# Joint mask addends made in place by GpSimd, and token routing in two groups, in a gated attention and mixture-of-experts kernel

## What was changed

GpSimd spreads the padding masks of batches 1 to 3 over all partitions, scales them, and keeps the differences from batch to batch. Before each batch it adds the difference in place to the four mask tiles (`joint_mask`), when TensorE has read them for the batch before; from batch 1 on TensorE makes the mask with one matmul. The inverse roots of both norms move from VectorE to GpSimd, in other instructions of the same method. Routing takes two groups of 8 tiles instead of three. VectorE's coefficients take one operation less.

```diff
...
+        turns = [r_last[:, at:at + S // 2].bitcast(BF16) for at in (0, S // 2, 2 * M + ROW)]
+        pads8 = before_hi[:, 3, 0:(B - 1) * S // 4].bitcast(U8).rearrange("p (b t) -> p b t", b=B - 1)
...
-        GROUPS = ((0, 2 * KT), (2 * KT, 3 * KT), (3 * KT, NT))
+        GROUPS = ((0, 2 * KT), (2 * KT, NT))
+        HOMES = ((0, 2 * KT), (2 * KT, 3 * KT), (3 * KT, NT))
...
+            pool.dma_start(pads8[:, :, :].rearrange("p b t -> p (b t)"),
+                           mask_bt[1:B, :].rearrange("b t -> (b t)").partition_broadcast(P)).then_inc(s_p8, 16)
...
+            def inverse_root(norm, a, z, to):
+                v, y, t = veps[:, norm, a:z], guess[:, norm, a:z], tmp[:, norm, a:z]
+                link(pool.tensor_scalar(v, mv[:, norm, a:z, 1], EPS, None, ALU.add))
+                link(pool.tensor_scalar(y.bitcast(I32), v.bitcast(I32), -0.5, float(RSQRT_MAGIC), ALU.mult, ALU.add))
+                for n in range(3):
+                    link(pool.tensor_tensor(t, y, y, ALU.mult))
+                    link(pool.tensor_tensor(t, t, v, ALU.mult))
+                    link(pool.tensor_scalar(t, t, -0.5, 1.5, ALU.mult, ALU.add))
+                    link(pool.tensor_tensor(y if n < 2 else to, y, t, ALU.mult))
+            def score_scales(a, z):
+                inverse_root(0, a, z, guess[:, 0, a:z])
+                link(pool.tensor_scalar(nesc[:, a:z], guess[:, 0, a:z], -scale, None, ALU.mult))
+                pool.tensor_scalar(esc[:, a:z], guess[:, 0, a:z], scale, None, ALU.mult).then_inc(s_esc, 1)
+            def joint_mask(b, k):
+                pool.wait_ge(s_sc, KT * (b - 1) + k + 1)
+                pool.tensor_tensor(mask_s[:, k, :], mask_s[:, k, :], turns[b - 1], ALU.add).then_inc(s_both, 1)
+            pool.wait_ge(s_p8, 16)
+            for b in range(1, B):
+                last = pool.tensor_scalar(turns[b - 1], pads8[:, b - 1, :], MASKED, None, ALU.mult)
+            link(last)
+            for b in range(B - 1, 1, -1):
+                link(pool.tensor_tensor(turns[b - 1], turns[b - 1], turns[b - 2], ALU.subtract))
+            pool.wait_ge(s_sd, 1)
+            score_scales(0, KT)
+            for k in range(KT):
+                joint_mask(1, k)
+            pool.wait_ge(s_st, 1)
+            score_scales(KT, 2 * KT)
             pool.wait_ge(s_wi[0], 32)
             for c in range(DC):
                 last = pool.tensor_copy(wi_hi[:, 0, c, :], wi_sb[:, 0, c, :])
             last.then_inc(s_hi[0], 1)
-            pool.wait_ge(s_esc, 2)
-            split_low(pool, 0)
+            pool.wait_ge(s_sd, 2)
+            score_scales(2 * KT, NT)
+            pool.wait_ge(s_tg, 1)
+            for c, by in enumerate((-1.0, -root)):
+                last = pool.tensor_scalar(mean2[:, c, :], mv[:, 0, :, 0], mean_add[:, 0:1], by, ALU.add, ALU.mult)
+            last.then_inc(s_m2, 1)
+            for k in range(KT):
+                low_quarter(pool, 0, k)
+                pool.wait_ge(s_both, KT)
+                joint_mask(2, k)
             for b in range(1, B):
                 pool.wait_ge(s_x1, KT * (b - 1))
                 low_quarter(pool, b, 0)
@@ -421,6 +475,20 @@
                 low_quarter(pool, b, 2)
                 pool.wait_ge(s_x1, KT * (b - 1) + 2)
                 low_quarter(pool, b, 3)
+                if b == 1:
+                    pool.wait_ge(s_both, 2 * KT)
+                    for k in range(KT):
+                        joint_mask(3, k)
...
+            pool.wait_ge(s_sq, NT)
+            inverse_root(1, 0, NT, rstd[:, :])
+            pool.tensor_tensor(extra[:, :, 2 * TOP_K + 1], mean2[:, 0, :], rstd[:, :], ALU.mult)
+            pool.tensor_copy(extra[:, :, 2 * TOP_K], rstd[:, :])
+            pool.wait_ge(s_tp, B + 1)
+            link(pool.tensor_tensor(gap[:, :], top[:, :, 0], top[:, :, 1], ALU.subtract))
+            pool.tensor_tensor(gap[:, :], gap[:, :], rstd[:, :], ALU.mult).then_inc(s_gap, 1)
+            pool.tensor_copy(extra[:, :, TOP_K:2 * TOP_K], index[:, :, 0:TOP_K]).then_inc(s_norm, 1)
...
+                else:
+                    pe.wait_ge(s_both, i - KT + 1)
                 if i >= 2:
                     pe.wait_ge(s_t2, i - 1)
-                pe.matmul(ps_mask[i % 2][:, :], ident_h[:, :], mask_s[:, k, :], start=True, stop=False)
-                pe.matmul(ps_mask[i % 2][:, :], batch_sel[:, b, :], mask_b[:, :], start=False, stop=True)\
-                  .then_inc(s_sc, 1)
+                last = pe.matmul(ps_mask[i % 2][:, :], ident_h[:, :], mask_s[:, k, :], start=True, stop=b > 0)
+                if b == 0:
+                    last = pe.matmul(ps_mask[i % 2][:, :], batch_sel[:, b, :], mask_b[:, :], start=False, stop=True)
+                last.then_inc(s_sc, 1)
...
                 if i == NT - 5:
                     count(0)
-                if i == NT - 2:
-                    count(1)
             route(NT - 1)
             place(0)
-            place(1)
             warm(bank[3], 4)
-            count(2)
+            count(1)
...
+                dve.wait_ge(s_esc, min(b, 2) + 1)
                 dve.tensor_tensor(ebi[:, i:i + 1], smax[:, i:i + 1], nesc[:, i:i + 1], ALU.mult).then_inc(s_eb, 1)
...
             for i in range(KT):
                 last = first_stats(i)
-            link(last)
-            score_scales(0, KT)
-            dve.wait_ge(s_esc, 1)
+            last.then_inc(s_sd, 1)
+            dve.wait_ge(s_sd, 1)
             for k in range(KT):
                 attend(0, k)
             for i in range(2 * KT, NT):
                 last = first_stats(i)
-            link(last)
+            last.then_inc(s_sd, 1)
+            dve.wait_ge(s_sd, 2)
             dve.wait_ge(s_st, 1)
-            score_scales(KT, NT)
-            dve.wait_ge(s_esc, 2)
             dve.wait_ge(s_tg, 1)
-            for c, by in enumerate((-1.0, -root)):
-                step(dve.tensor_scalar(mean2[:, c, :], mv[:, 0, :, 0], mean_add[:, 0:1], by, ALU.add, ALU.mult))
             dve.wait_ge(s_cm, 1)
...
-                onehots(0, i)
-            top2(*GROUPS[1])
+                onehots(i)
+            top2(2 * KT, 3 * KT)
+            top2(3 * KT, NT - 1)
+            top2(NT - 1, NT)
             choose(*GROUPS[1])
             low_quarter(dve, 4, 2)
             low_quarter(dve, 4, 3)
-            locate(1)
...
-            dve.wait_ge(s_sq, NT)
-            at = step(guessed(1, 0, NT))
-            for n, i in enumerate(range(*GROUPS[1])):
-                if n >= 3:
-                    onehots(1, i)
-                    continue
-                onehot_lane(1, i, 0)
-                need(at)
-                at = step(squared(1, 0, NT))
-                onehot_column(1, i, 0)
-                need(at)
-                at = step(error(1, 0, NT))
-                onehot_lane(1, i, 1)
-                need(at)
-                at = step(better(1, 0, NT, rstd[:, :] if n == 2 else None))
-                onehot_column(1, i, 1).then_inc(s_oh, 1)
-            norm_at = at
-            top2(NT - KT, NT - 1)
-            top2(NT - 1, NT)
-            choose(*GROUPS[2])
...
-            gap_at = step(dve.tensor_tensor(gap[:, :], top[:, :, 0], top[:, :, 1], ALU.subtract))
-            step(dve.tensor_copy(extra[:, :, TOP_K:2 * TOP_K], index[:, :, 0:TOP_K]))
-            need(norm_at)
-            dve.tensor_tensor(extra[:, :, 2 * TOP_K + 1], mean2[:, 0, :], rstd[:, :], ALU.mult)
-            dve.tensor_copy(extra[:, :, 2 * TOP_K], rstd[:, :]).then_inc(s_norm, 1)
-            need(gap_at)
-            dve.tensor_tensor(gap[:, :], gap[:, :], rstd[:, :], ALU.mult).then_inc(s_gap, 1)
-
-
-            a, z = GROUPS[2]
-            dve.wait_ge(s_rank, 3)
+            a, z = GROUPS[1]
+            dve.wait_ge(s_rank, 2)
...
```

More of the change, by code:

```diff
@@ L135, in gated_attention_moe @@
         mask_s = r_y[:, 0:KT * S // 2].bitcast(BF16).rearrange("p (k t) -> p k t", k=KT)
+        r_last = region[:, ROW_BUFS * ROW + 6 * D:]
+        turns = [r_last[:, at:at + S // 2].bitcast(BF16) for at in (0, S // 2, 2 * M + ROW)]
+        pads8 = before_hi[:, 3, 0:(B - 1) * S // 4].bitcast(U8).rearrange("p (b t) -> p b t", b=B - 1)
         zero_rows = region[:, ROW_BUFS * ROW + 6 * D + 2 * M:ROW_BUFS * ROW + 6 * D + 2 * M + ROW]
@@ L178, in gated_attention_moe, with onehot @@
         wslot = sb("wslot", [P, TILES])
-        GROUPS = ((0, 2 * KT), (2 * KT, 3 * KT), (3 * KT, NT))
+        GROUPS = ((0, 2 * KT), (2 * KT, NT))
+        HOMES = ((0, 2 * KT), (2 * KT, 3 * KT), (3 * KT, NT))
         r_onehots = (region[:, ROW_BUFS * ROW:ROW_BUFS * ROW + 4 * S], onehots_2, r_y[:, 0:TOP_K * KT * P])
-        def onehot(g, which, i, c):
-            a, z = GROUPS[g]
-            t = r_onehots[g].bitcast(F16)
+        def onehot(which, i, c):
+            home = max(0, i // KT - 1)
+            a, z = HOMES[home]
+            t = r_onehots[home].bitcast(F16)
             at = (which * (z - a) * TOP_K + (i - a) * TOP_K + c) * P
@@ L217, in gated_attention_moe @@
         s_ms = sem("mask_addends_made")
```

(36 more changed lines are left out.)

## The computation

```python
# x (4, 512, 512), ctx (4, 512, 128), mask_st (512, 512) and mask_bt (4, 512) boolean
q, k = ctx @ Wq.T + bq, ctx @ Wk.T + bk
scores = (q @ k.T) * 128 ** -0.5 * layernorm(x)
scores = where(mask_st[None] | mask_bt[:, None, :], -inf, scores)
x = x + tanh(g_attn) * softmax(scores)               # (4, 512, 512)
n = layernorm(x).reshape(2048, 512)                  # mixture of 8 experts, 2 for each token
top, idx = top_k(n @ w_gate, 2); w = softmax(top)
y = sum over the two of w * ((silu(n @ wi_0[e]) * (n @ wi_1[e])) @ wo[e])
out = x + tanh(g_ffn) * y
```

## The kernel as it stood

| | |
|---|---|
| time, median of 3 runs | 312.96 us (311.88 to 314.04) |
| profiled execution, own time | 314.8 us |
| its span | 313.0 us |
| TensorE, VectorE, ScalarE, GpSimd busy | 89%, 70%, 57%, 43% |
| chain of waits by engine | TensorE 76%, VectorE 12%, DMA 3%, ScalarE 3% |
| slot rows ready, first gather issued | 104.9 us, 105.2 us |

### One profiled run, no edit

How to read it: one execution, slowest core, us unless ns; L and a number is a source line. 1 busy time by engine, 2 the same in 40 slices (tenths; PEclk the granted TensorE clock), 3 DMA queues, 4 the chain that set the end, 5 groups by cost and what they waited for, 6 DMA issues and landing times.

```text
span 313.0 us, 5522 instructions
## 1 busy us (share of the span) xinstructions
PE 279.9 (89%) x1341; PEld 205.2 (66%) x1341; DVE 219.0 (70%) x637; ACT 178.3 (57%) x389; POOL 135.1 (43%) x129
## 2 busy tenths in 40 slices
PE   7778779999775769999999999999999999999970
PEld 3232235756673247888888888888888888888740
DVE  0869999889979895676676766767667667676520
ACT  2693678985558244466465564664655646556530
POOL 8102754340000441546545555465464554634431
PEclk9995799976955599999999999999999999999996
DMA  5999987566972341464564764744655555565310
GB/s 177 356 364 348 348 272 270 197 208 228 328 285 103 69 129 49 70 127 80 104 112 87 133 98 102 121 90 102 110 100 109 92 111 93 94 128 67 39 24 0
DMA packets 31822, 46.36 MB, mean 148 GB/s; under 512 B 5868, under 2 KB 16880, under 8 KB 31792
## 3 DMA queue, kind: packets, MB, share of 16 engines
q0 software_dynamic: 9008, 19.32, 32.4%
q1 hardware_dynamic: 19760, 26.54, 25.1%
q10 hardware_dynamic: 3024, 0.15, 0.5%
HBM read 28.62 MB, written 19.21 MB: 153 GB/s over the span
## 4 chain that ended last, share of the span: by engine, by line
PE 76%; DVE 12%; DMA 3%; ACT 3%; issue 3%; POOLq 1%; SPq 1%; DVEq 0%; ACTq 0%
PE bank L891 35%; PE bank L917 17%; PE bank L872 5%; PE bank L738 3%; DMA region<-in_mask_SxS_bk_dram 3%; PE bank L701 3%; PE bank L901 3%; PE bank L778 2%; PE bank L765 2%; DVE region L1081 2%; DVE stats L971 2%; DVE region L1078 1%; PE bank L748 1%; DVE before_hi L1004 1%; PE bank L747 1%
## 5 line engine op out<-in xcount | busy, mean ns | idle before, releaser
L445 POOL DMA_INDIRECT out_dram<-y_sb,slot_row x39 | 63.4, 1626 | 84.1 <-ACT y_sb L665 52.5
L1278 DVE TENSOR_TENSOR wo_lo<-wo_sb,wo_hi 128x512 fp32r<-128x512 f32 x76 | 49.2, 689 | 45.2 <-ACT wo_hi L650 44.9
L650 ACT ACTIVATE wo_hi<-wo_sb 128x512 fp32r x76 | 43.8, 624 | 45.2 <-PE bank L917 38.5
L437 POOL DMA_INDIRECT xg<-normed_rows,slot_row x39 | 40.4, 1035 | 50.9 <-DVE slot_row L1220 35.7
L891 PE MATMUL bank<-wi_hi,xgT_hi 128*128 x156 | 45.7, 414 | 0.9 <-ACT xgT_hi L633 0.9
L891 PE MATMUL bank<-wi_lo,xgT_hi 128*128 x156 | 42.8, 396 | 0.0
L891 PE MATMUL bank<-wi_hi,xgT_lo 128*128 x156 | 42.5, 393 | 0.0
L640 ACT ACTIVATE gate<-bank 128x256 f32<-128x256 f32 x39 | 14.9, 383 | 39.7 <-PE bank L891 39.7
L891 PEld LDWEIGHTS bank<-wi_lo,xgT_hi 128*128 128x128 f32 x156 | 29.4, 189 | 6.9
L891 PEld LDWEIGHTS bank<-wi_hi,xgT_lo 128*128 128x128 f32 x156 | 29.3, 188 | 6.7
L891 PEld LDWEIGHTS bank<-wi_hi,xgT_hi 128*128 128x128 f32 x156 | 26.5, 189 | 4.7 <-issue 1.1
(11 more groups left out here) (160 smaller groups left out, 466.4 us busy)
## 6 DMA issues: line engine op xcount, KB each, us to landing
wi_sb<-in_L_ffn_wi_dram SPq DMA_DIRECT2D x16, 512.0 KB, 8.9
normed_rows<-wo_sb SPq DMA_DIRECT2D x4, 1024.0 KB, 4.3
out_dram<-wo_sb SPq DMA_DIRECT2D x4, 1024.0 KB, 8.1
wo_sb<-in_L_ffn_wo_dram SPq DMA_DIRECT2D x8, 512.0 KB, 8.5
wo_sb<-in_x_dram SPq DMA_DIRECT2D x3, 1024.0 KB, 10.2
before_hi<-in_ctx_dram SPq DMA_DIRECT2D x4, 256.0 KB, 9.9
wo_sb<-in_x_dram SPq DMA_DIRECT2D x2, 512.0 KB, 7.3
xg<-normed_rows,slot_row POOLq DMA_INDIRECT x39, 4.1
```

The lines of the kernel that those rows point to most:

```text
L437: pool.indirect_dma_start(xg[:, q, :], None, rows, bass.IndirectOffsetOnAxis(ap=slot_row[:, j:j + 1], axis=0)).then_inc(s_g[q], 16)
L445: pool.indirect_dma_start(out, bass.IndirectOffsetOnAxis(ap=slot_row[:, j:j + 1], axis=0), y_sb[:, j % 2, :], None, bounds_check=tokens - ...
L650: act.activation(wo_hi[:, c, :], wo_sb[:, bass.ds(e, 1), c, :].rearrange("p a d -> p (a d)"), ACT.Copy).then_inc(s_woh, 1)
L1278: dve.tensor_tensor(wo_lo[:, c, :], wo_sb[:, bass.ds(e, 1), c, :].rearrange("p a d -> p (a d)"), wo_hi[:, c, :], ALU.subtract).then_inc(s_ ...
```

## Timing with the edit

Run time went up by 2.6%.

The changed kernel took 321.38 us (median, 320.69 to 324.27) against 313.5 us in the same comparison: ratio 1.0265, 95% interval 1.0177 to 1.0354. Its profiled span is 319.6 us, 6.6 us above the 313.0 us of before.

The account below looks back on a forecast made before the run. The prediction took the kernel's time to move with the expert loop's start, which waits for the slot rows; 313 - 3 (start) - 4.5 (routing), with zero for the attention loop, gave 305.5, stated as 306 us, range 300.5 to 312.

Parts of the forecast that it names:

- The loop, put at zero: Attention loop: one mask matmul less in later tiles gains 2.5 us, GpSimd's twelve sums give back 2.5, so zero.
- 2.5 us gained by the mask matmuls: Attention loop: TensorE leads the chain of waits; each matmul saved advances it 0.3 us, minus 2.5 over eight tiles.
- 2.5 us lost in collisions: Attention loop: GpSimd's twelve sums, up to 1.26 us each, collide with VectorE, whose colliding residual took 1.86; 2.5 given back.
- The start, put at -3 us: Start, first scales to batch 1: batch 0 ends about 1 us later, small operations leaving VectorE give minus 4; sum minus 3.
- the chain of small operations: Start, after the statistics of batches 2 and 3: the chain from 29.7 to 33.9 leaves VectorE, minus 4 us.
- near 19: Start: first score scales on GpSimd, some 16 linked operations at 0.25 us after the mask rows, end near 19 instead of 14.5.
- VectorE was to catch up: Start, batch 0: VectorE catches up after late scales since TensorE has run ahead; batch 0 ends about 1 us later.
- Routing, put at -4.5 us: Routing: two groups remove a wait and one round of choosing, counting and locating; second norm leaves VectorE; minus 4.5 us.
- The wait that was to go: Routing: count 1 stood in TensorE's queue ahead of the last token tile, and TensorE waited 3.77 us for it.
- the last logits are made while VectorE builds the first one-hots: Routing: with two groups the last logits overlap VectorE's first one-hots; part of the minus 4.5 us.
- the sentence on the slower side: Whole kernel: late sums holding VectorE and late scales lose 18 us against 10 gained, about 320 us; slower at 0.08.
- The expert loop: Expert loop behind routing: keeps its work, so the time moves by as much as its start, which waits for slot rows.

## Looking back

### Why the prediction was wrong

**The main cause.** The kernel became slower because GpSimd's twelve joint mask sums, each of 128x512, hold up VectorE, which sets the pace of the attention loop. With the sums cut to 2 of 512 columns, all else as changed, the kernel took 313.98 us, ratio to the kernel before 1.0024 (0.998 to 1.0068), instead of 321.38 us, ratio 1.0265; with the sums made in full but not awaited by TensorE it stayed at 320.08 us. In the loop of the changed kernel VectorE shows no wait for another engine, so neither mask tiles that come late nor TensorE's granted clock (0.900 on average against 0.921 before) made the loop longer: VectorE's own instructions did. Its residual, which adds the softmax to x and has two inputs in SBUF, averaged 1262 ns in the loop instead of 955, and 881 ns with the sums cut. Its exponent offset, one element per partition, averaged 506 ns instead of 296, but also 568 ns with the sums cut: in the loop it is stretched by GpSimd's other work too, the low parts of the expert weights. The first operation of each tile, with one input in SBUF and one in PSUM, stayed at 0.73 to 0.75 us. The Trainium skill, GPSIMD Engine Reference, section Specifications, says that GpSimd shares its SBUF interfaces with VectorE and contends with VectorE's instructions that have two SBUF inputs. This trace agrees: the residual stretches from 0.74 to as much as 1.87 us and the operation that reads PSUM doesn't.

**The loop, put at zero, was +5.8 us.** The prediction set 2.5 us gained by the mask matmuls against 2.5 us lost in collisions. Both sizes were wrong.
- The loss: it knew that a residual that collides with a GpSimd operation takes 1.86 us, but its 2.5 us pay for two or three collisions only. GpSimd worked without a gap from 41.9 to 70.0 us, so nearly every residual, offset and coefficient in it collided. The seven residuals between 41.9 and 67.6 us took 12.2 us together, 7.0 more than at the free 0.74; five offsets of 0.72 to 0.93 instead of 0.16 add 3.3 us, and two steps of the coefficients, 1.31 and 1.10 us instead of 0.22 and 0.17, add 2.0. From the last tile of batch 1 to the first of batch 3 the delay against the kernel before grew from 0.1 to 10.1 us; the last tiles gave 2.3 us back.
- The gain: TensorE leads the chain of waits, and that was taken to mean that each matmul saved shortens the loop. But before the change VectorE waited for the mask matmuls only 1.9 us in the whole loop, so less than 2.5 us could come back there. With the sums cut short, putting the second mask matmul back lengthened the loop by 1.1 us in the trace, and the time not at all within its interval (1.0008 against 1.0024).

**The start, put at -3 us, was +2.0 us.** That the chain of small operations for the later batches' score scales, 4 us long, leaves VectorE was right: the first tile of batch 1 begins 0.1 us after the last statistics instead of 4.2. Missed was the size of GpSimd's part in front of the first offset. The three scalings of mask rows took 1.50 us each, the rows end at 17.9 us and 16 small operations follow, each linked to the one before and 0.28 us apart, so the scales were ready at 22.5 us, not near 19. And VectorE was to catch up until batch 0 ended 1 us late; it ended 6.1 us late. The first offset came 6.5 us late, VectorE had only 2.1 us of waits for TensorE left to win back in that batch, and the sums for the next batch took 1.9 us of it, stretching three offsets to 1.14, 0.81 and 0.44 us. With the scales made ahead of the mask rows the loop began at 29.15 us instead of 35.82, but then TensorE waited 6.25 us for batch 2's first sum and 2.7 us of span were left.

**Routing, put at -4.5 us, was -0.6 us.** The wait that was to go was TensorE's wait of 3.77 us for VectorE's second choice of experts, in front of a pair count. The step that failed is "the last logits are made while VectorE builds the first one-hots". TensorE's code for the last tile also waits until the best two of batch 2 are found, since their logits lie in the same PSUM bank; VectorE found them only behind sixteen one-hot pairs. So the wait of 3.77 us became one of 3.21 us for the best two, and behind it TensorE still had to place the first pairs and run its warm-up matmuls. With the best two of batch 2 found ahead of the one-hots routing took 25.69 us instead of 28.14, 3.0 us less than before the change. The other 1.5 us are about what VectorE lost at the first pair count, for which it waited 2.31 us instead of 0.52, with the best two moved as well: TensorE was busy without a pause from 74 to 88.6 us and came to that count late. Its granted clock was 0.52 there, nearly all of it the lower level of 1.2 GHz, after it had been busy 5.1 of the 8 us from 58 to 66 us at the full clock; eight router matmuls took 1.71 us instead of 0.96. No run changed this wait alone.

**Right, in part by luck,** was the sentence on the slower side, with slower at a chance of 0.08: it named sums that hold VectorE and late scales at the start, and "about 320 us". But its sum was another. It had 18 us lost, twelve residuals 1.1 us longer each and 5 us of late scales, where the loop's residuals took 4.9 us and its offsets 2.5 us more, and the late scales 6.1. It had 10 us gained (its own terms of 4, 2.5 and 4.5 make 11), of which some 7 came: 4.1 from the small chain, 1.9 from VectorE's waits for mask matmuls, 1.2 behind the loop. Nor did VectorE wait in the loop for sums that came late. The expert loop kept its 195.2 us, as forecast.

**Left open.** How GpSimd's cost divides between the sums and the moved norms was not tried one by one. With the sums cut short the offsets still averaged 568 ns beside the low parts of the weights, which GpSimd begins at 41.4 us there and at 32.5 before the change, behind the moved norm's operations; what the norm costs in that way is not shown.

### What to carry to other kernels

Work moved to an engine that is idle on average is priced by what that engine holds while it works: here 12 sums, 15.4 us of GpSimd's time, cost 7.3 us of span in stretched VectorE instructions, which GpSimd's busy share of 43% before the change did not show. Look for the instructions that already collide in the trace before, and ask how many of them will meet an engine without pauses. Of an engine that leads the chain of waits, ask how long the others really wait for it before its saved time is booked. Before a wait is called removed, read every wait in the code of the instruction behind it, not only the one that ended last.

### What the runs showed of the hardware

- A VectorE instruction of one element per partition can last as long as the GpSimd operations beside it: 2.63 us beside three in a row of 1.24 us each, against 0.16 us alone.
- GpSimd took 1.50 us to scale 128x512 from uint8 to bf16, more than 1.15 us for the sum of two bf16 tiles and against 0.61 us for a copy of 128x512 f32. In the run with the scales first, two offsets that fell into these scalings, at 17.68 and 19.91 us, took 0.16 us, and one at 15.66 us took 0.60: not every GpSimd operation held VectorE to its end.
- Not only VectorE's instructions with two input tensors were held: beside GpSimd's low parts a `tensor_scalar` of 128x4 with one took 1.31 us instead of 0.22, while the reciprocal behind it took its usual 0.17:

```profile
53.85 1.31 DVE L1069 TENSOR_SCALAR live<-smax,tgates 128x4 f32<-128x4 f32 x1
55.08 0.17 DVE L1071 RECIPROCAL coef<-esum 128x4 f32<-128x4 f32 x1
```

- Most GpSimd operations on 4 to 16 elements per partition, each linked to the one before, took 0.19 to 0.25 us and came every 0.28 to 0.30 us.
